# Attention of a decoder layer: merged small operations and a new order in VectorE's and GpSimd's steps

### Which function is being tuned?

```python
q = rmsnorm(rope((h @ w_qc @ w_qup) as 8 heads of 64)); k = rmsnorm(rope(h @ w_k)); v = h @ w_v
kc, vc = means of k and v over blocks of 32 tokens            # two blocks in a sequence of 64
comp = softmax([q.kc * scale where the block is complete, sink])[..., :2] @ vc
sel  = softmax(causal q.k * scale) @ v                          # both blocks are always selected
sw   = softmax([causal q.k * scale, sink])[..., :64] @ v        # the window of 64 is the whole sequence
out  = (g0 * comp + g1 * sel + g2 * sw) / max(g0 + g1 + g2, 1e-6), g = sigmoid(q @ w_gate + b_gate)
x1   = layernorm(x + (out @ w_out_group) @ w_out)
```

### What was edited?

- The factor 1/8 moves out of sc8 into gg (for k), made once. sc8, its buffer and its product L433 go; the exponentials, nb and the blocks' scores take rinv itself, so VectorE waits for inv_rms.
- The blocks' scores are written beside a constant copy of the sinks (u3), so one maximum and one difference take the place of two each.
- The exponentials' sums go straight into den; the copy of Z goes. The three weights come from one reciprocal of denominator times (1 + exp) times the gates' sum, all on 24 elements. In VectorE's step 35 operations become 28.
- The two rope products become one, which reads the two halves of 16 in reverse order.
- Where both a tile s-1 and a tile s-8 are live, the variance is put as a tenth element beside the nine mean squares, and one power serves both; xo finds its factor in rinv (function `rstd`). In the drain, without a tile s-1, the power on one element stays.
- GpSimd's step begins with the mixing, then rope, gates and the power. VectorE's begins with the maximum, nb and r, then sum of squares, bn_stats, mean square, block sums, variance; xo, which stood first, is behind them; the rope sum stands later, and the denominators' tail stays last.
- New waits: ScalarE's exponentials for `mixing` two tiles back; r for x1_done two back; the power for the variance and for x1_done 11 back.

The core of the diff. Of VectorE's step only the new text stands here; the lines it replaces are those printed above. GpSimd's rope and gates stood ahead of the mixing.

```diff
...
+        ms = sb("ms", [P, 2, 10])
+        rinv = sb("rinv", [P, 4, 10])
...
+        u3 = sb("u3", [P, H, 3])
...
+        den = sb("den", [P, 2, H, 3])
...
+        def rstd(t):
+
+            if t + 7 < tiles:
+                return rinv[:, (t + 7) % 4, 9:10], inv_rms, t + 8
+            return rs[:, t % 2:t % 2 + 1], ln_rstd, t + 8 - tiles
...
                     e.wait(act, maxed)
                     e.free(act, mixed, 4)
+                    e.free(act, mixing, 2)
                     for g in range(H):
                         last = nc.scalar.activation(E[:, e.u4, g, :], ps_Sh[:, g // 4, g % 4, 0:D], ACT.Exp,
-                                                    bias=nb[:, e.u2, g:g + 1], scale=sc8[:, e.u4, g:g + 1],
-                                                    accum_out=Z[:, e.u2, g:g + 1])
+                                                    bias=nb[:, e.u2, g:g + 1], scale=rinv[:, e.u4, g:g + 1],
+                                                    accum_out=den[:, e.u2, g, 1:2])
...
@@ -422,15 +407,33 @@
                     G.tensor_tensor(
                         Pv, Pv, pc[:, f.u2, :, :].rearrange("p h n -> p (h n)").unsqueeze(2)
                         .to_broadcast([P, 2 * H, 32]), ALU.add).then_inc(mixed, 1)
+                if b.live:
+                    b.wait(pool, kq_copied)
+                    b.free(pool, roped, 1)
+                    q = qk[:, b.u4, :, :]
+                    G.tensor_tensor(tb[:, :, :].rearrange("p h (w k) -> p h w k", w=2),
+                                    q[:, :, 0:32].rearrange("p h (w k) -> p h w k", w=2)[:, :, ::-1, :],
+                                    sin[:, :].rearrange("p (w k) -> p w k", w=2).unsqueeze(1).to_broadcast([P, 9, 2, 16]),
+                                    ALU.mult).then_inc(sined, 1)
+                if e.live:
+                    e.wait(pool, scores_kept)
+                    e.free(pool, small_exp, 2)
+                    c = n.add(G.tensor_tensor(gl[:, :, :], s5[:, e.u2, :, 2:5],
+                                              rinv[:, e.u4, 0:H].unsqueeze(2).to_broadcast([P, H, 3]), ALU.mult))
+                    n.upto(c)
+                    G.tensor_tensor(arg[:, e.u2, :, 4:7], nbg[:, :].unsqueeze(1).to_broadcast([P, H, 3]),
+                                    gl[:, :, :], ALU.subtract).then_inc(gate_args, 1)
                 if k.live:
                     k.wait(pool, ln_var)
-                    G.tensor_tensor(rs[:, k.u2, :], ve[:, k.u2, :], halfneg[:, 0:1], ALU.pow).then_inc(ln_rstd, 1)
+                if k.live and not b.live:
+                    G.tensor_tensor(rs[:, k.u2:k.u2 + 1], ve[:, :], halfneg[:, 0:1], ALU.pow).then_inc(ln_rstd, 1)
                 if b.live:
                     b.wait(pool, mean_sq)
                     b.free(pool, exped, 4)
-                    G.tensor_tensor(rinv[:, b.u4, :], ms[:, b.u2, :], halfneg[:, 0:9], ALU.pow).then_inc(inv_rms, 1)
-                    b.wait(pool, inv_rms)
-                    G.tensor_tensor(sc8[:, b.u4, :], rinv[:, b.u4, 0:H], root[:, :], ALU.mult).then_inc(scales, 1)
+                    b.free(pool, x1_done, 11)
+                    w = 10 if k.live else 9
+                    G.tensor_tensor(rinv[:, b.u4, 0:w], ms[:, b.u2, 0:w], halfneg[:, 0:w],
+                                    ALU.pow).then_inc(inv_rms, 1)
             unrolled(slot, tiles, LAG, U)
 
...
+            n.add(V.tensor_copy(u3[:, :, 2], snk[:, :]))
             for h in range(2):
-                n.add(V.tensor_tensor(gg[:, h, :], gq[:, :], gk[:, :], ALU.mult))
+                n.add(V.scalar_tensor_tensor(gg[:, h, :], gq[:, :], D ** -0.5, gk[:, :], ALU.mult, ALU.mult))
             n.add(V.tensor_scalar(wg[:, :], wgate[:, :], gqc[:, 0:1], None, ALU.mult))
             n.settle()
             for h in range(2):
...
 
             def slot(at):
                 b, c, d, e, f, k, l = (Tile(at, m) for m in (1, 2, 3, 4, 5, 8, 9))
...
                 if e.live:
                     e.wait(dve, scored)
                     n_max = n.add(V.tensor_reduce(mx[:, :].rearrange("p (a h) -> p a h", a=2),
...
                     V.tensor_copy(s5[:, e.u2, :, :].rearrange("p (a h) w -> p a h w", a=2),
                                   ps_Sh[:, :, :, D:W]).then_inc(scores_kept, 1)
                     n.upto(n_max)
...
+                    e.wait(dve, inv_rms)
                     e.free(dve, exped, 2)
...
+                    V.scalar_tensor_tensor(nb[:, e.u2, :], mx[:, :], -1.0, rinv[:, e.u4, 0:H], ALU.mult,
                                            ALU.mult).then_inc(maxed, 1)
+                if k.live:
+                    k.wait(dve, y_done)
+                    k.wait_ring(dve, x_in, 16)
+                    k.free(dve, x1_done, 2)
+                    V.tensor_tensor(r[:, k.u2, :], ps_y, xt[:, k.u2, :], ALU.add).then_inc(y_added, 1)
+                if b.live:
+                    b.wait(dve, squared)
+                    n_ss = n.add(V.tensor_reduce(ss[:, :], sq[:, b.u2, :, :], AX.X, ALU.add))
+                if k.live:
+                    k.wait(dve, y_added)
+                    n_bn = n.add(V.bn_stats(st[:, :], r[:, k.u2, :]))
+                if b.live:
+                    n.upto(n_ss)
+                    b.free(dve, inv_rms, 2)
+                    V.tensor_scalar(ms[:, b.u2, 0:9], ss[:, :], 1.0 / D, 1e-6, ALU.mult, ALU.add).then_inc(mean_sq, 1)
+                if k.live:
+                    n.upto(n_bn)
+                    n_mv = n.add(V.bn_aggr(mv[:, k.u2, :], st[:, :]))
+                if d.live:
+                    d.wait(dve, kT_copied)
+                    V.tensor_reduce(KB[:, d.u2, :, :, 64:66],
+                                    KB[:, d.u2, :, :, 0:D].rearrange("p b h (n k) -> p (b h) n k", n=2),
+                                    AX.X, ALU.add).then_inc(k_means, 1)
+                if k.live:
+                    n.upto(n_mv)
+                    if b.live and b.t >= 2:
+                        dve.wait_ge(inv_rms, b.t - 1)
+                    if not b.live:
+                        dve.wait_ge(ln_rstd, max(k.t + 7 - tiles, 0))
+                    V.tensor_scalar(ms[:, b.u2, 9:10] if b.live else ve[:, :], mv[:, k.u2, 1:2], 1e-5, None,
+                                    ALU.add).then_inc(ln_var, 1)
+                if l.live:
+                    inv_std, done, count = rstd(l.t)
+                    dve.wait_ge(done, count)
+                    l.wait_ring(dve, stored, 16, back=2)
+                    V.tensor_scalar(xo[:, l.u2, :], r[:, l.u2, :], mv[:, l.u2, 0:1], inv_std,
+                                    ALU.subtract, ALU.mult).then_inc(x1_done, 1)
+                if e.live:
+                    e.wait(dve, scores_kept)
+                    n_un = n.add(V.scalar_tensor_tensor(
+                        u3[:, :, 0:2], s5[:, e.u2, :, 0:2], 1.0 / 32,
+                        rinv[:, e.u4, 0:H].unsqueeze(2).to_broadcast([P, H, 2]), ALU.mult, ALU.mult))
                 if b.live:
                     b.wait(dve, kq_copied)
                     q = qk[:, b.u4, :, :]
                     n_ta = n.add(V.tensor_tensor(ta[:, :, :], q[:, :, 0:32],
                                                  cos[:, :].unsqueeze(1).to_broadcast([P, 9, 32]), ALU.mult))
                 if e.live:
...
                     n.upto(n_un)
...
+                    n_mc = n.add(V.tensor_reduce(mc[:, :], u3[:, :, :], AX.X, ALU.max))
                     e.wait(dve, maxed)
                     e.free(dve, small_exp, 2)
                     n.add(V.tensor_tensor(arg[:, e.u2, :, 3], snk[:, :], nb[:, e.u2, :], ALU.add))
...
                 if c.live:
                     c.wait(dve, inv_rms)
                     c.wait(dve, roped)
...
                     V.scalar_tensor_tensor(kd[:, c.u2, :, :], qk[:, c.u4, 8:9, :].to_broadcast([P, 2, D]),
                                            rinv[:, c.u4, 8:9], gg[:, :, :], ALU.mult,
                                            ALU.mult).then_inc(k_normed, 1)
...
+                if e.live:
+                    n.upto(n_mc)
+                    n_arg = n.add(V.tensor_tensor(arg[:, e.u2, :, 0:3], u3[:, :, :],
+                                                  mc[:, :].unsqueeze(2).to_broadcast([P, H, 3]), ALU.subtract))
+                if b.live:
+                    n.upto(n_ta)
+                    b.wait(dve, sined)
+                    V.tensor_tensor(q[:, :, 0:32], ta[:, :, :], tb[:, :, :], ALU.add).then_inc(roped, 1)
+                if e.live:
+                    n.upto(n_arg)
+                    dve.sem_inc(args, 1)
                 if f.live:
                     f.wait(dve, small_exp)
...
+                    n_dg = n.add(V.tensor_scalar(dg[:, :, :], ex[:, f.u2, :, 4:7], 1.0, None, ALU.add))
+                    n.add(V.tensor_reduce(den[:, f.u2, :, 0], ex[:, f.u2, :, 0:3], AX.X, ALU.add))
+                    n_den = n.add(V.tensor_tensor(den[:, f.u2, :, 2], den[:, f.u2, :, 1], ex[:, f.u2, :, 3], ALU.add))
+                    n.upto(n_dg)
```

(73 more changed lines are left out.)

52 lines of the change are left out of this document (1 added, 51 removed).

### Where does the old version spend its time?

How to read it: one execution, slowest core, us unless ns; L and a number is a source line. 1 busy time by engine, 2 the same in 40 slices (tenths; PEclk the granted TensorE clock), 3 DMA queues, 4 the chain that set the end, 5 groups by cost and what they waited for, 6 DMA issues and landing times.

```text
span 766.1 us, 17009 instructions
## 1 busy us (share of the span) xinstructions
PE 566.3 (74%) x4773; PEld 430.0 (56%) x4773; DVE 554.0 (72%) x1891; ACT 444.2 (58%) x1363; POOL 460.7 (60%) x553
## 2 busy tenths in 40 slices
PE   4766777777777775797998897873109898989864
PEld 2444555555555554465676665552008888888831
DVE  2589999999999985368688988963406666666514
ACT  2588777878787772496687565430005555555515
POOL 4568777777777753555556487778741444445533
PEclk9999889999998897598999999885559999999998
DMA  6144444531111111200111111011111222122164
GB/s 233 55 161 174 172 149 145 179 122 34 34 44 33 37 31 31 73 26 22 36 40 40 36 54 33 29 50 46 53 45 50 66 58 71 53 70 61 37 204 130
DMA packets 69468, 57.78 MB, mean 75 GB/s; under 512 B 22133, under 2 KB 64250, under 8 KB 67074
## 3 DMA queue, kind: packets, MB, share of 16 engines
q1 hardware_dynamic: 64450, 46.14, 19.5%
q0 software_dynamic: 4352, 8.47, 3.3%
q10 hardware_dynamic: 576, 2.10, 0.7%
HBM read 25.86 MB, written 31.33 MB: 75 GB/s over the span
## 4 chain that ended last, share of the span: by engine, by line
PE 19%; issue 17%; POOL 15%; DMA 3%; DVE 3%; ACT 2%; SPq 1%; POOLq 0%; ACTq 0%; DVEq 0%
PE ps L1300 8%; POOL l_keys L957 6%; POOL disp_dram L982 5%; PE ps L1325 4%; PE ps L1306 2%; PE ps L1336 2%; POOL l_rs L964 2%; POOL x_xr L969 2%; DMA l_R<-y_dram 1%; PE ps L1280 1%; DMA out_x<-l_keys 1%; ACT l_keys L1398 1%; POOL y_dram L1409 1%; POOL l_W1l L973 1%; PE ps L827 1%
## 5 line engine op out<-in xcount | busy, mean ns | idle before, releaser
L1409 POOL DMA_INDIRECT y_dram<-l_keys,m_blk x72 | 70.5, 979 | 97.2 <-ACT l_keys L1376 83.2
L350 ACT ACTIVATE a_E<-a_ps,a_nb,a_sc 128x64 f32<-128x64 f32 x256 | 99.6, 408 | 10.6 <-DVE a_nb L473 9.6
L431 POOL TENSOR_TENSOR a_rinv<-a_ms,a_halfneg 128x9 f32<-128x9 f32 x32 | 57.7, 1803 | 33.4 <-DVE a_ms L546 33.4
L309 PE MATMUL a_ps<-a_tab,a_xTt 128*128 128x512 f32 x64 | 38.9, 692 | 46.9 <-DVE a_r L488 41.5
L982 POOL DMA_INDIRECT disp_dram<-l_R,x_pos x64 | 62.9, 983 | 17.5 <-issue 17.3
L957 POOL TENSOR_TENSOR l_keys<-x_kT,l_table 128x1024 f32<-128x1024 f32 x32 | 62.0, 1937 | 6.7 <-ACT x_kT L906 6.4
L1441 DVE TENSOR_SCALAR m_lin<-ps 128x512 f32<-128x512 f32 x36 | 24.9, 691 | 49.5 <-PE ps L1306 48.4
L964 POOL TENSOR_TENSOR l_rs<-x_ve,l_halfneg 128x2 f32<-128x2 f32 x32 | 23.9, 748 | 57.2 <-DVE x_ve L1113 56.9
L350 ACT ACTIVATION_READ_ACCUMULATOR a_E<-a_ps,a_nb,a_sc 128x1 f32 x256 | 53.3, 208 | 0.0
L1376 ACT ACTIVATE l_keys<-ps,m_blk 128x128 f32<-128x128 f32 x72 | 22.6, 364 | 44.1 <-PE ps L1325 43.5
L1022 DVE TENSOR_SCALAR l_R<-x_r,x_mv,l_rs 128x256 f32<-128x256 f32 x32 | 20.3, 635 | 35.1 <-POOL l_rs L964 27.7
(11 more groups left out here) (234 smaller groups left out, 1943.8 us busy)
## 6 DMA issues: line engine op xcount, KB each, us to landing
disp_dram<-l_R SPq DMA_DIRECT2D x16, 1040.0 KB, 4.2
m_blk<-disp_dram SPq DMA_DIRECT2D x72, 65.0 KB
a_xTt<-in_xT SPq DMA_DIRECT2D x32, 64.0 KB, 3.8
l_W1l<-in_w SPq DMA_DIRECT2D x1, 2048.0 KB
a_VB<-v_dram SPq DMA_DIRECT2D x128, 16.0 KB, 2.0
a_xt<-in_x SPq DMA_DIRECT2D x32, 64.0 KB, 2.0
x_dram<-a_xo SPq DMA_DIRECT2D x32, 64.0 KB, 1.7
x_xa<-x_dram SPq DMA_DIRECT2D x32, 64.0 KB, 1.9
```

Of the source, the lines that this page charges most:

```text
L309: nc.tensor.matmul(flat[:, 0:512], xTt[:, a.u2, :], wqkv[:, 0:512], start=True, stop=True)
L350: last = nc.scalar.activation(E[:, e.u4, g, :], ps_Sh[:, g // 4, g % 4, 0:D], ACT.Exp, bias=nb[:, e.u2, g:g + 1], scale=sc8[:, e.u4, g:g + 1],
L431: G.tensor_tensor(rinv[:, b.u4, :], ms[:, b.u2, :], halfneg[:, 0:9], ALU.pow).then_inc(inv_rms, 1)
L1409: G_.indirect_dma_start(out=Y[:, :], out_offset=bass.IndirectOffsetOnAxis(ap=blk[:, (2 * q + j) % NB, P:P + 1].bitcast(I32), axis=0), in_= ...
```

### How long did it take before?

| what | us |
|---|---|
| median of 3 runs | 760.65 (759.75 to 760.77) |
| profiled execution | 767.93 |
| its span | 766.1 |
| busy: TensorE, VectorE, ScalarE, GpSimd | 566.3, 554.0, 444.2, 460.7 |
| first maximum of the scores (L465), last | 27.2, 283.3 |
| last xo (L461) | 301.7 |

### Did it help?

The kernel now needs 6.4% less time.

The changed kernel takes **711.23 us** (median of 4 runs, 709.62 to 713.02) against 760.2 for the kernel before (4 runs): ratio 0.9358, interval 0.9331 to 0.9385, 49.0 us less. The prediction said 718. The profiled execution took 709.62 us, span 707.6.

The account below looks back on a forecast made before the run. VectorE was taken to bound attention's steady state, partly standing still behind GpSimd. Gains of 37.7 (24 steps, 8.52 to 6.95 us), 3.0 filling and 2 draining sum to 42.7 us, giving 718 us, range 709 to 732.

Parts of the forecast that it names:

- What bound the kernel: Attention's steady state: VectorE, 98% busy, sets the 8.52 us step, 2.33 of it standing still behind GpSimd's products.
- VectorE's work, 5.7 us: VectorE's work per attention step, without standing still, falls from 6.2 to 5.7 us through 7 fewer operations.
- The tail: Chain of ten gate and denominator operations ending VectorE's step: 1.5 us instead of 1.84.
- the slower rival: GpSimd's single rope product with reversed operand is slow; the step worsens from 4.1 us on, 780 at 5 us; chance 0.03.
- What is late next: Per attention step after the change: ScalarE 6.65 us, TensorE 6.4 at full clock, VectorE 5.7 plus waits; step taken as 6.95.
- The wait for y: VectorE, before the sum r, stands still until TensorE's product y is done: 0.5 us a step.
- small stalls begin to show: Added to ScalarE's 6.65 us step: 0.2 for a tensor_scalar behind GpSimd's rope product, 0.1 for late arguments, giving 6.95.
- The drain: End of the attention stage: products still collide there, three or four steps lose 0.5 us, a gain of 2 us.
- The filling: Five steps of the filling pipeline before the steady state go from 7.5 to 6.9 us, a gain of 3.0 us.
- locks that move: Rival: nb falls inside the second mixing product and tensor_scalars wait; VectorE binds at 7.4 to 7.7, 731 to 738; chance 0.17.
- the 0.95 us a step: Upper bound for VectorE's SBUF-to-SBUF tensor_scalars waiting beside GpSimd products; 0.2 was taken; paid in full, the step is 7.7.
- the forecast's own 712 to 724: Likeliest case: VectorE no longer binds attention, a step of 6.7 to 7.2 us; chance 0.70.

Follow-up runs that it names:

- merge_only: The kernel before with all merged operations except the joined power, both engines' orders as before: 737.76 us, ratio 0.9746, step 7.76 us.
- nine_exps: The changed kernel with a ninth 128x64 exponential a step on ScalarE, into a spare buffer: 722.65 us in one run, step 7.02 us.
- kb_then_bias: The changed kernel with ScalarE's two copies of k moved to VectorE, both ahead of nb: 720.94 us, ratio 0.952, step 7.15 us.
- pool_old_order: The changed kernel with GpSimd alone in its old order (rope, gates, mixing, power): 723.78 us in one run, step 6.96 us.

### Why was the prediction right, and where it was off?

- **What bound the kernel**: right. The orders alone, with every operation kept, bring 1.57 us a step, and merge_only still shows 2.1 us of standing still where the prediction counted 2.33 before.
- **VectorE's work, 5.7 us**: 5.6 from merge_only. The tail, put at 1.5 us, takes 1.43 from dg to pc (158.92 to 160.35); dd, which stands in it, takes 182 ns.
- **GpSimd**: rope product 0.80 (0.95 predicted, and the slower rival needed 4.1), power 1.99 (1.95). The product's bounds were 0.7 and 1.4.
- **What is late next**: right. ScalarE bare was put at 6.65 a step; the step is 6.63, and ScalarE is busy for 6.54 of it. The wait for y is 0.61 for 0.5, the clock 1.00 for 0.90. TensorE's idle stretch of 1.7 us a step is now two of 0.5. The Trainium skill (TensorE: Matmul & The Clock Gate, "The HAM clock gate"), by which activity releases the throttle, leaned the same way, and the trace agrees as far as it goes. But the prediction's own reason, that the idle stretch goes, does not account for it: merge_only keeps a stretch of 1.8 us a step (23.7 / 13, longest 1.8; before 40.8 / 23, longest 2.2), and its clock is 1.00. What raised it stays open.
- **The step that failed**: "Three engines are within 0.3 us of each other, so small stalls begin to show", the term that put 0.2 for a tensor_scalar and 0.1 for late arguments on top of 6.65. Both stalls were too large and were charged to the bound. Of the tensor_scalars behind or beside the rope product xo did not stand at all (337 ns), and ms stood 0.04 us in the median (192 ns, 154 at best; 0.13 in the step shown). The arguments were not late: ScalarE has no wait before L359 in the steady stretch. And ScalarE, 98.6% busy, did not notice what stood on VectorE; in nine_exps even a stall of 0.8 us in nb costs the step nothing. The step, 6.63, lies just under the prediction's lowest, 6.65. 6.95 for 6.63 makes 23 x 0.32 = 7.4 us too little gained.
- **The drain**: too much gained. The 24th step and the drain were put at 1.57 + 2 = 3.6 and gave 1.3. The filling gave 2.8 for 3.0, and the first maximum came 0.7 earlier, which was not forecast and is absent in the second profile of the changed kernel (27.4 us, for 27.2 before and 26.5 in its first). 42.7 + 7.4 - 2.3 + 0.5 = 48.3, against 48.4 measured: two errors cancel in part, by luck.
- **The rival "locks that move"**: did not happen in this order, but was close. nb passes in the gap between two products, and in kb_then_bias misses it by 0.08 us, and the step is 7.15 for 6.64. The rule of the Trainium skill (SBUF — State Buffer, "Who interferes with whom"), that a tensor_scalar from SBUF to SBUF waits as well, is borne out where the two meet: xo takes 811 ns beside a product in pool_old_order, and 337 in the changed kernel, where the rope product is over (156.91) when xo starts (157.31). So the 0.95 us a step that the prediction names by that rule did not occur.

The result, 711.2, is 0.8 below the forecast's own 712 to 724, and inside the range of 709 to 732. The step of 6.63 is likewise just below the forecast's 6.7 to 7.2.

### What carries over to other kernels?

When two engines hold each other up over SBUF, look for operations with two durations in the source rows, and change which operation lies beside which before making any shorter: here the orders brought twice what fewer operations did. Charge a stall to the engine that has it, and to the step only if that engine has no slack against the next bound. Before taking work off the new bound, write out the next loop too: 0.4 us taken off ScalarE brought nothing, and the step stayed at 6.64, held, as far as the order in time tells, by a loop through the two other engines.
